# A vision-transformer block on one core: a new stage order, with four small changes beside it

## The edit

The four stage lists are new. Beside that: the spread of the attention weights goes into four PSUM banks at a time instead of two; the scan of a chunk is four instructions, one for each block of channels, instead of one; the low halves of the K, V and Wo weights are made on DVE in one pass instead of by a scaling on ACT and a subtraction on POOL; DVE takes the odd blocks of P in all chunks instead of the last alone; the scaling of th becomes an ACT stage of its own (I), the exponential of the gate another (E); the statistics of O start as pairs of tiles are done; and expert 0's tokens are scaled by ACT as rows of Y and transposed by PE, where before PE spread the scores over a bank and DVE multiplied the transposed tokens by them.

```diff
-        PE_ORDER = """A0 W1 A1 B0 T0 W2 W0 Q00 A2 Q01 B1 Q02 Q03 T1 S0 L0 Q10 W3 B2 Q11 R0 V0 T2 Q12 P0
-                   Q13 S1 L1 O0 Q20 Q21 R1 V1 Q22 N0 G0 K0 Q23 M0 P1 O1 S2 L2 X0 N1 G1 R2 V2 H00 H01 K1
-                   P2 M1 H02 X1 O2 N2 H03 H10 D0 H11 G2 H12 K2 M2 X2 H13""".split()
-        ACT_ORDER = """A0 W1 W0 A1 B0 W2 T0 Q00 Q01 A2 B1 Q02 Q03 T1 S0 W3 L0 Q10 Q11 R0 B2 Q12 P0 Q13 T2
-                    S1 L1 Q20 R1 Q21 O0 N0 Q22 P1 G0 Q23 S2 O1 L2 N1 X0 R2 H00 H01 G1 P2 H02 X1 H03 D0
-                    O2 H10 N2 H11 G2 H12 X2 H13""".split()
-        DVE_ORDER = """A0 U1 U2 W0 B0 C0 W2 A1 W1 T0 B1 C1 Q00 A2 U3 W3 Q01 Q02 Q03 T1 S0 L0 Q10 B2 C2 Q11
-                    R0 V0 Y0 Q12 Q13 P0 T2 S1 L1 O0 Q20 N0 Z0 Q21 R1 V1 Y1 Q22 P1 G0 Q23 S2 O1 N1 Z1 L2
-                    X0 R2 V2 Y2 H00 H01 G1 P2 H02 X1 O2 H03 N2 Z2 H10 H11 D0 G2 H12 X2 H13""".split()
-        HIGH_AT = "Q10 Q21".split()
-        WEIGHTS_AT = "T2 S1 L1 O0 Q20 G0".split()
-        NEXT_WEIGHTS_AT = "Z1 R2 H01 P2 H10 D0".split()
+        PE_ORDER = """T0 Q00 Q01 Q02 T1 Q03 S0 L0 Q10 R0 V0 Q11 Q12 T2 Q13 S1 L1 O0 R1 Q20 V1 Q21 Q22 G0 K0 M0 Q23
+                   X0 S2 H00 L2 H01 R2 H02 O1 H03 V2 D0 G1 K1 M1 X1 O2 H10 H11 G2 K2 H12 M2 H13 X2""".split()
+        ACT_ORDER = """B0 T0 Q00 Q01 B1 Q02 Q03 T1 S0 L0 Q10 B2 R0 I0 Q11 Q12 Q13 T2 P0 S1 L1 I1 R1 Q20 Q21 N0 Q22
+                    G0 E0 Q23 I2 X0 S2 H00 P1 H01 L2 R2 H02 H03 N1 G1 E1 X1 P2 H10 H11 N2 G2 H12 E2 H13 X2""".split()
+        DVE_ORDER = """A0 B0 C0 W0 A1 U1 U2 W1 B1 T0 C1 Q00 A2 Q01 B2 U3 Q02 Q03 T1 L0 Q10 C2 R0 Q11 V0 Q12 Y0
+                    Q13 P0 T2 L1 O0 N0 Q20 Z0 R1 Q21 V1 Q22 G0 Q23 X0 Y1 H00 P1 H01 L2 H02 O1 N1 H03 Z1 R2 V2
+                    G1 X1 Y2 P2 H10 O2 H11 N2 Z2 H12 G2 H13 X2""".split()
+        HIGH_AT = "Q10 H01".split()
+        WEIGHTS_AT = "R0 R0 L1 L1 L1 R1".split()
+        NEXT_WEIGHTS_AT = "N1 R2 R2 H10 O2 H11".split()
+        SPREAD_BANKS = [(3, 4, 6, 7), (3, 4, 6, 7), (0, 1, 7, 0)]
...
+        def x0_bank(k):
+
+            return bank[5 + 2 * k]
...
-                    for m in range(0, MK, 2 if c == NCH - 1 else 1):
+                    for m in range(0, MK, 2):
...
-            act.wait_ge(ow_hi, 1)
-            A.activation(ow, ow, ACT.Copy, scale=SW).then_inc(w_scaled, 1)
...
                 elif stage[0] == "X":
-                    act.wait_ge(x0_ready, EK * (c + 1))
+                    act.wait_ge(sc_ready, c + 1)
+                    for s in sl:
+                        A.activation(Y[:, s, :], Y[:, s, :], ACT.Copy, scale=SC[:, s, 0:1]).then_inc(x0_scaled, 1)
                     for k in range(EK):
-                        tokens_hi(0, EK * c + k)
+                        act.wait_ge(x0_mm, EK * c + k + 1)
+                        A.activation(xh[0][c][:, k, :], x0_bank(k)[:, 0:w], ACT.Copy, scale=SXS).then_inc(xs_hi, 1)
...
+                elif stage[0] == "U":
+                    a = c * EK * INNER
+                    if c < 3:
+                        dve.wait_ge(qw_hi, c + 1)
+                        low_half(qwl[:, a:a + EK * INNER], qw[:, a:a + EK * INNER], SW, qwh[:, a:a + EK * INNER]
+                                 ).then_inc((kw_lo, vw_lo)[c - 1], 1)
+                    else:
+                        dve.wait_ge(ow_hi, 1)
+                        low_half(owl, ow, SW, owh).then_inc(ow_lo, 1)
...
-                    steps.then(V.tensor_tensor_scan(STt, DEC, U, 0.0, ALU.mult, ALU.add))
+                    for m in range(MK):
+                        a = m * B * SEG
+                        steps.did(V.tensor_tensor_scan(STt[:, a:a + B * SEG], DEC[:, a:a + B * SEG],
+                                                       U[:, a:a + B * SEG], 0.0, ALU.mult, ALU.add))
+                    steps.wait()
...
-                    dve.wait_ge(s0_mm, c + 1)
-                    for k in range(EK):
-                        V.tensor_tensor(X32[:, k, col0(c):col0(c) + w], y2T[:, k, col0(c):col0(c) + w],
-                                        bank[5][:, 0:w], ALU.mult).then_inc(x0_ready, 1)
-                    dve.wait_ge(x0_ready, EK * (c + 1))
                     for k in range(EK):
                         dve.wait_ge(xs_hi, EK * c + k + 1)
-                        tokens_lo(0, EK * c + k)
+                        low_half(xl[0][c][:, k, :], x0_bank(k)[:, 0:w], SXS, xh[0][c][:, k, :]).then_inc(xs_lo, 1)
...
                 elif stage[0] == "X":
-                    pe.wait_ge(sc_ready, c + 1)
                     bank5_free(stage)
-                    for s in sl:
-                        a, n = slot_cols(s, c)
-                        ins = mm(bank[5][:, a:a + n], SC[:, s, 0:1].to_broadcast([P, P]), ident[:, 0:n],
-                                 start=True, stop=True)
-                    ins.then_inc(s0_mm, 1)
...
+                    for k in range(EK):
+                        for s in sl:
+                            pe.wait_ge(x0_scaled, s + 1)
+                            a, n = slot_cols(s, c)
+                            ins = nc.tensor.transpose(x0_bank(k)[:, a:a + n], Y[0:n, s, k * P:(k + 1) * P],
+                                                      ident[0:n, 0:n])
+                        ins.then_inc(x0_mm, 1)
```

More of the change, by code:

```diff
@@ L208, in vit_tower @@
         q0 = at([4, MK, WMAX], start=0)
-        U, STt, DEC = (at([MK * B * SEG], start=NCH * DK * CW + i * MK * B * SEG) for i in range(3))
+        xh0c, xl0c = [at([EK, WMAX], F16)], [at([EK, WMAX], F16)]
+        U, STt, DEC = (at([MK * B * SEG]) for _ in range(3))
+        sg, Tt = at([2, WMAX]), at([2, WMAX])
         Us, STs, DECs = (t.rearrange("p (m b t) -> p m b t", m=MK, b=B) for t in (U, STt, DEC))
@@ L212, in vit_tower @@
         OUT = at([TILES, E])
-        xh1, xl1 = at([EK, COLS], F16), at([EK, COLS], F16)
+        xh1, xl1 = at([EK, COLS], F16, start=4 * MK * WMAX + EK * WMAX), at([EK, COLS], F16)
         at = region("odd_chunk", 4 * MK * WMAX)
@@ L218, in vit_tower @@
         X32 = at([EK, COLS], start=0)
-        xh0, xl0 = at([EK, COLS], F16), at([EK, COLS], F16)
-        sg, Tt = at([2, WMAX]), at([2, WMAX])
+        for c in range(1, NCH):
+            xh0c.append(at([EK, CW], F16))
+            xl0c.append(at([EK, CW], F16))
         prod = at([EK * NSP, B, NEXP], start=0)
@@ L223, in vit_tower @@
         q_, qk_, vp_, th_ = ([t[:, i] for t in (q0, q1)] for i in range(4))
-        xh, xl = [xh0, xh1], [xl0, xl1]
+        xh = [xh0c, [xh1[:, :, col0(c):col0(c) + width(c)] for c in range(NCH)]]
+        xl = [xl0c, [xl1[:, :, col0(c):col0(c) + width(c)] for c in range(NCH)]]
         stats = sb("stats", [P, 4, 6])
@@ L277, in vit_tower @@
         kw_lo, vw_lo = sem("kw_lo"), sem("vw_lo")
-        w_scaled, ew_scaled = sem("w_scaled"), sem("ew_scaled")
+        ew_scaled = sem("ew_scaled")
         tokw_lo, qw_lo, ow_lo = sem("tokw_lo"), sem("qw_lo"), sem("ow_lo")
@@ L299, in vit_tower @@
                                                    sem("sc_ready"))
-        s0_mm, raw_mm, raw_ready = sem("s0_mm"), sem("raw_mm"), sem("raw_ready")
-        x0_ready, h2sp_ready = sem("x0_ready"), sem("h2sp_ready")
+        x0_scaled, x0_mm = sem("x0_scaled"), sem("x0_mm")
+        raw_mm, raw_ready = sem("raw_mm"), sem("raw_ready")
         ge_ready, count_mm, flags_read = sem("ge_ready"), sem("count_mm"), sem("flags_read")
@@ L547, in _ @@
                 c = int(stage[1])
[L548 to L558, removed]
+                if stage[0] in "WU":
                     continue
@@ L578, in _ @@
                 for e, stages in ((0, WEIGHTS_AT), (1, NEXT_WEIGHTS_AT)):
-                    if stage in stages:
-                        i = stages.index(stage)
+                    for i in (i for i, at_ in enumerate(stages) if at_ == stage):
                         part = wst[:, e, i * HID:(i + 1) * HID]
@@ L664, in tokens_hi @@
                 a, w = col0(c), width(c)
-                A.activation(xh[par][:, k, a:a + w], X32[:, k, a:a + w], ACT.Copy, scale=SXS).then_inc(xs_hi, 1)
+                A.activation(xh[par][c][:, k, :], X32[:, k, a:a + w], ACT.Copy, scale=SXS).then_inc(xs_hi, 1)
             def hidden(e, par, c, m):
@@ L731, in _ @@
                                  ).then_inc(th_ready, 1)
[L732 to L736, removed]
+                elif stage[0] == "I":
+                    act.wait_ge(th_ready, MK * (c + 1))
+                    A.activation(th[:, :, 0:w], th[:, :, 0:w], ACT.Identity, bias=half32[:], scale=SO / 2
+                                 ).then_inc(sig_ready, 1)
                 elif stage[0] == "S":
@@ L756, in _ @@
                     for m in range(MK):
[L757 to L762, removed]
+                        act.wait_ge(o_odd if m % 2 else o_ready, MK // 2 * c + m // 2 + 1)
                         A.activation(oTh[:, m, 0:w], qk_[par][:, m, 0:w], ACT.Copy).then_inc(o_hi, 1)
@@ L768, in _ @@
                                      ).then_inc(y2T_ready, 1)
+                elif stage[0] == "E":
```

(65 more changed lines are left out.)

## What the kernel has to compute

```python
h = layernorm(concat(cls, patches @ W + b) + pos)        # 32 images, 36 patches, 256 wide
h = concat(cls_tok, h)                                   # 38 tokens an image
y = layernorm(h)
q, k, v = y @ Wq + bq, y @ Wk + bk, y @ Wv + bv          # 8 heads of 64
def step(state, qkv):                                    # a scan along the tokens
    attn = softmax(sum(q_t * k_t, -1) * scale, -1)       # over the heads
    state = decay * state + (1 - decay) * attn[..., None] * v_t
    return state, state
out = (q * states + sigmoid(q * aug)) @ Wo + bo
h = h + layernorm(out) * ln_scale + ln_bias
xt = layernorm(h)
scores = softmax(xt @ wg)                                # 8 experts
top_scores, sel = top_k(scores.T, 1024)                  # each expert takes 1024 of 1216 tokens
routed = xt[sel] * top_scores
y_e = (silu(routed @ w1[e]) * (routed @ w3[e])) @ w2[e]
h = h + scatter_add(y_e, sel)
```

## Where the time went without the edit

| what | value |
|---|---|
| time, median of 3 runs (lowest to highest) | 486.24 us (486.06 to 487.11) |
| span of the profiled execution | 484.8 us |
| PE busy | 426.5 us (88%) |
| DVE busy | 315.5 us (65%) |
| ACT busy | 184.6 us (38%) |
| POOL busy | 143.5 us (30%) |
| chain that ended last | PE 62%, DVE 22%, ACT 5%, issue 4%, POOL 3% |

### Its profile

The page is one execution under the profiler, slowest core; times in us unless marked ns, Lnnn a source line. Parts: engine busy times, 40 slices in busy tenths (PEclk is TensorE's granted clock), DMA queues, the critical chain, the costliest instruction groups (busy, mean ns, idle before and its releaser), DMA issues.

```text
span 484.8 us, 8149 instructions
## 1 busy us (share of the span) xinstructions
PE 426.5 (88%) x3070; PEld 281.9 (58%) x3070; DVE 315.5 (65%) x636; ACT 184.6 (38%) x362; POOL 143.5 (30%) x139
## 2 busy tenths in 40 slices
PE   2988976956945998799899899999999999999996
PEld 2764442624522675466556576676676676776775
DVE  3776496699388573896879567466566566564353
ACT  4734646133241526342243343433433433433321
POOL 1165318456064022132253305215214214200000
PEclk9997979977776698999999999999999999999999
DMA  8700600000000000400054004004004000000001
GB/s 317 313 0 2 260 1 0 1 0 1 1 0 0 1 0 1 152 33 1 4 229 179 1 1 179 2 1 180 0 0 179 0 0 0 1 0 2 1 34 70
DMA packets 6871, 26.08 MB, mean 54 GB/s; under 512 B 1880, under 2 KB 2320, under 8 KB 5432
## 3 DMA queue, kind: packets, MB, share of 16 engines
q1 hardware_dynamic: 6808, 25.66, 14.1%
q0 software_dynamic: 32, 0.00, 0.0%
HBM read 24.34 MB, written 1.32 MB: 53 GB/s over the span
## 4 chain that ended last, share of the span: by engine, by line
PE 62%; DVE 22%; ACT 5%; issue 4%; POOL 3%; DMA 2%; SPq 1%; DVEq 0%; ACTq 0%; POOLq 0%
PE bank L1192 20%; PE bank L1193 19%; PE bank L1194 19%; DMA front<-xT 2%; DVE front L1106 2%; DVE odd_chunk L986 2%; DVE front L1093 2%; DVE front_weights L1010 2%; DVE stats L803 2%; PE bank L1478 2%; ACT Y L702 1%; DVE H L1144 1%; POOL front L574 1%; DVE front L797 1%; POOL rstd L531 1%
## 5 line engine op out<-in xcount | busy, mean ns | idle before, releaser
L986 DVE SCALAR_TENSOR_TENSOR odd_chunk<-bank,odd_chunk 128x384 f32<-128x384 f32 (+1 forms) x96 | 53.2, 554 | 83.2 <-PE bank L1194 77.9
L684 ACT ACTIVATE front_weights<-odd_chunk 128x384 f16<-128x384 f32 (+1 forms) x96 | 50.3, 524 | 114.0 <-DVE odd_chunk L986 114.0
L1010 DVE TENSOR_TENSOR front_weights<-odd_chunk,front_weights 128x384 f16<-128x384 f32 (+1 forms) x96 | 65.3, 680 | 23.5 <-ACT front_weights L684 22.8
L595 POOL TENSOR_TENSOR odd_chunk<-y2T,front 128x384 f32<-128x384 f32 (+1 forms) x42 | 49.7, 1216 | 100.0 <-DVE odd_chunk L797 37.0
L1192 PE MATMUL bank<-wh,front_weights 128*128 128x256 f16 x288 | 78.5, 273 | 0.3 <-DVE front_weights L1010 0.3
L1194 PE MATMUL bank<-wh,front_weights 128*128 128x256 f16 x288 | 78.5, 273 | 0.0
L1193 PE MATMUL bank<-wl,front_weights 128*128 128x256 f16 x288 | 78.5, 273 | 0.0
L674 ACT ACTIVATE odd_chunk<-bank 128x384 f32<-128x384 f32 (+1 forms) x96 | 46.1, 480 | 82.3 <-PE bank L1194 82.0
L1192 PE MATMUL bank<-odd_chunk,wh 128*128 128x384 f16 (+1 forms) x192 | 64.9, 338 | 6.1 <-DVE odd_chunk L986 6.0
L1193 PE MATMUL bank<-odd_chunk,wh 128*128 128x384 f16 (+1 forms) x192 | 65.0, 339 | 0.0
L1194 PE MATMUL bank<-odd_chunk,wl 128*128 128x384 f16 (+1 forms) x192 | 64.7, 337 | 0.0
(11 more groups left out here) (208 smaller groups left out, 775.4 us busy)
## 6 DMA issues: line engine op xcount, KB each, us to landing
wst<-w SPq DMA_DIRECT2D x8, 1024.0 KB, 5.1
wst<-w SPq DMA_DIRECT2D x8, 512.0 KB, 5.9
front<-score_rows SPq DMA_DIRECT2D x6, 576.0 KB, 6.4
front<-xT SPq DMA_DIRECT2D x2, 1152.0 KB, 10.2
wst<-wqkv SPq DMA_DIRECT2D x1, 1536.0 KB, 15.0
front<-xT SPq DMA_DIRECT2D x2, 576.0 KB, 6.1
out_patch<-front SPq DMA_DIRECT2D x3, 384.0 KB, 2.3
wst<-tok_w SPq DMA_DIRECT2D x1, 768.0 KB, 4.3
```

The lines of the kernel that those rows point to most:

```text
L595: ins = G.tensor_tensor(X32[:, k, a:a + w], y2T[:, k, a:a + w], sB[:, par, a:a + w], ALU.mult)
L684: A.activation(Hh[:, (par + c) % 2, m, 0:w], Tt[:, m % 2, 0:w], ACT.Copy).then_inc(h_hi, 1)
L986: V.scalar_tensor_tensor(out=Tt[:, m % 2, 0:w], in0=hidden_bank(static, e, i, 1)[:, 0:w], scalar=ST_ / (SXS * SW), in1=sg[:, m % 2, 0:w], ...
L1010: V.tensor_tensor(Hl[:, (par + c) % 2, m, 0:w], Tt[:, m % 2, 0:w], Hh[:, (par + c) % 2, m, 0:w], ALU.subtract).then_inc(h_lo, 1)
```

## Forecast, written ahead of the run

The prediction took 90 to 180 us as bound by a chain of waits, mostly over DVE, and PE's lost clock. Of about 18 us won it kept 9: 486.2 - 9 = 477 us, 465 to 486 in 8 of 10 cases.

## Timing with the edit

The edit cost 5.9% of the run time.

The changed kernel takes 515.4 us (median of 4 runs, 511.73 to 517.75) where the kernel before, on the same chip, takes 486.4 us: a ratio of 1.0589, with a 95% interval of 1.0544 to 1.0634. It is slower by about 29 us. The profiled executions have spans of 515.8 and 484.8 us; that of the changed kernel is the longest of its four (509.8 to 515.8 us).

The account below looks back on a forecast made before the run.

Parts of the forecast that it names:

- An earlier end of this chain moves the end of the kernel: Between 90 and 180 us: PE is nearly full behind the chain of waits, mostly over DVE, so ending it earlier shortens the kernel.
- Its products give PE work while chunks 1 and 2 finish: Expert 0's first hidden block on DVE needs chunk 0 alone, comes some 25 us earlier, and its products fill PE.
- Of about 18 us won I keep 9: Whole kernel: about 18 us won by the new lists, 9 us kept after losses, from 486.2 to 477 us.
- The pieces that were named: Taken off the chain: POOL's sum (about 2.5 us), Y of chunk 1 (3.91), scan (3.64) and Y (3.09) of chunk 2.
- Some 6 us lost: On PE, Wo of chunk 2 right behind chunk 1's tokens waits for Y and P, some 6 us.
- 2 to 3 us more: On PE, no hidden block stands behind the last tokens, a further loss of 2 to 3 us.
- About 2.5 us less: Sum ahead of Wo of chunk 0, 5.83 us on POOL: half goes to DVE, leaving about 2.5 us less.
- Three weight halves come to DVE, two multiplications a chunk leave it: On DVE: its work for chunk 2 stays, three weight halves are added and two multiplications a chunk removed; no size given.
- The way to the other side: New waits ahead of chunk 2's Wo and last tokens, busier DVE, lower PE clock: about 491 us; slower given 0.17.

## Afterwards

### Why the prediction was wrong

**The main cause.** The order of the second half of the stage lists, behind the last q, k, v block, made the kernel slower. With that half alone put back the kernel took 492.6 us instead of 515.4: 23 of the 29 us. From the end of that block to the first work behind the lists PE was busy for 57.8 us of 105.1 after, 58.9 of 74.0 before, and 57.7 of 80.9 with the half put back: the work took about as long, the waits came on top. In the changed order PE and DVE wait for each other in turn, and for ACT. From the end of the last q, k, v block to the start of Wo of chunk 2, 67.6 us, PE was busy for 36.4 us and DVE for 38.4; before, the same stretch took 46.6 us (33.7 and 28.4 us busy).

**"An earlier end of this chain moves the end of the kernel."** The rule held, but the chain was cut at the wrong place; this is the step that failed. The forecast took the first hidden block of expert 0 for the end of the chain and counted on its coming some 25 us sooner. It did come 21 us sooner (132.6 us instead of 153.5). But what opens the long, full stretch of experts is the last token of the last chunk: the score search and the blocks behind the lists need all three chunks. That point moved from 193.9 to 222.7 us, and the rest of the kernel behind it took nearly the same (290.9 us before, 293.1 after). Work of expert 0 done earlier is no gain there; it has to be done anyway, and it was taken from the places where it filled waits.

**"Its products give PE work while chunks 1 and 2 finish."** They did the opposite: being in the lists ahead of chunks 1 and 2, they held these up. Wo of chunk 1 started at 144.9 us instead of 123.1, the scan of chunk 2 at 160.3 instead of 146.0, Wo of chunk 2 at 185.2 instead of 166.5. Put one at a time into the kernel with the second half put back, expert 0 ahead of Wo of chunk 1 cost 8.0 us. Y and P of chunk 2 behind the tokens of chunk 1 measured 7.5 us more; the intervals of the times just touch, but the trace shows a wait of 10.04 us for that P. The hidden blocks and down product spent ahead of chunk 1's gate measured 4.8 us more, which is not clear of noise. A list that each engine walks in order turns "earlier" for one chunk into "later" for the others. The Trainium skill ("PSUM — Partial Sum Buffer", section "Engine vs sequencer instructions") states that the queues of ScalarE, VectorE and GpSimdE are strict FIFO; the traces agree: once the scan of chunk 2 had ended, at 165.9 us, DVE stood idle for 5.61 and 2.43 us, for the gate and tokens of chunk 1, and did Y of chunk 2, which stands behind them in its list, only at 176.3. Where Y and P of chunk 2 were put ahead of these, PE did not wait for P, and Wo of chunk 2 started at 174.9 us instead of 185.2.

**"Of about 18 us won I keep 9."** The pieces that were named add up to 13.1 us (2.5, 3.91, 3.64 and 3.09), not 18; what the rest was is not said. None of it reached the end of the kernel, since the last tokens of chunk 2 came later and not sooner.

**"Some 6 us lost" ahead of Wo of chunk 2 and "2 to 3 us more" at the last tokens.** The first measured 9.9 us, the second 3.1 and 1.3 us. Not foreseen was the largest wait, 11.0 us for the norm of chunk 2 behind its Wo, which only two hidden blocks of chunk 1 (4 us of products) were left to fill. The list of DVE adds to it: the last products of that Wo ended at 192.1 us, but DVE stood idle for 8.95 us for the first of these hidden blocks, which is ahead in its list, and took the statistics of Wo at 195.7. How much of the 11.0 us this is was not tried. Nor were 6.1 and 4.9 us foreseen for the attention weights and the spread of chunk 2.

**"About 2.5 us less" by halving the sum on POOL.** Right in size: the sum took POOL 3.0 us instead of 5.83, and Wo of chunk 0 began 2.2 us sooner (83.4 us instead of 85.6), though the lists ahead of it had changed too. It was lost at once: the products took 9.9 us instead of 7.0, at a granted clock of 0.68 instead of 1.00.

**"Three weight halves come to DVE, two multiplications a chunk leave it"**, counted as nothing. With all lists put back, the small changes, these among them, cost 4.9 us (ratio 1.0068 to 1.0132). The trace of that run shows 12.5 us of waits of PE for rows scaled on ACT, where before 4.0 us were waited at that stage.

**The way to the other side** was named rightly in kind, new waits ahead of Wo of chunk 2 and of the last tokens and a lower clock, but priced at 491 us, 5 us over the kernel before. The traces show eight waits of over 1.5 us in the second half, before four. The mean granted clock there did fall, from 0.76 to 0.71, but PE's busy time did not grow (57.8 us, before 58.9): the loss came as waits.

### What to carry to other kernels

Where engines walk fixed lists, the piece to bring forward is the one that the last chunk's last stage waits for; work that is due anyway and not urgent belongs into the waits of that chain. Before a reordering, write down for each engine which stage ends the chain in which the full stretch starts, and when, and check whether the new order moves that time and not the time of the first stage behind it. A move in a list can make a wait of its own: of four orders that moved entries of the slow lists back, two had a new wait, of 5.1 and 11.0 us, at the transposes of the gate, and none came below 510 us.

### What the runs showed of the hardware

The same products of Wo of chunk 0 took 7.00 us at a granted clock of 1.00 (before) and 9.94 us at 0.68 (after); the windows over just these pieces, before and after:

```profile
85.59:92.59 7.00, 7.00 (x57) 5.00 (x58) 2.60 (x9) 0.22 (x1) 2.50 (x3) 1.00 0.01 2
```

```profile
83.39:93.33 9.94, 9.94 (x58) 5.96 (x59) 2.61 (x11) 1.69 (x2) 1.38 (x2) 0.68 0.01 2
```

Both show PE as 100% busy: in this profile only the clock beside it tells the difference. 1.00 is the upper of the clock's two levels, 2.4 GHz. After, the first 6.40 us ran at 0.50, the lower level of 1.2 GHz, and the last 3.43 us at 1.00. What PE had done before does not look very different: it was busy for 5.6 of the 10.6 us ahead of this Wo in the kernel before, where the clock stayed at 1.00, and for 4.8 of 8.4 us after, where it fell.

The sum of the logits of chunk 2 (eight float32 products) took 5.28 us at a clock of 0.50 in the changed kernel, right behind two waits of 3.36 and 1.27 us, and 2.75 us at 1.00 with the second half of the lists put back, where PE came to it from a full stretch of Wo. From the end of the last q, k, v block to the first work behind the lists the mean clock was 0.76 before and 0.71 after. Single pieces between the waits were dearer, but over the whole stretch PE's busy time was about the same, 58.9 and 57.8 us.
